# GAT softmax in chunks of 16 steps with a running maximum, and graph convolutions that gather each edge tile once

### Which function is being tuned?

```python
def gcn_conv(x, src, dst, ew, W, b, n):          # self-loops appended to src, dst
    x = x @ W
    deg = segment_sum(ew, dst)
    dinv = where(deg > 0, rsqrt(deg), 0)
    norm = dinv[src] * ew * dinv[dst]
    return segment_sum(norm[:, None] * x[src], dst) + b

def gat_conv(x, src, dst, W, a_src, a_dst, b):    # self-loops appended to src, dst
    h = (x @ W).reshape(n, H, C)
    es = einsum('nhc,hc->nh', h, a_src)[src]
    ed = einsum('nhc,hc->nh', h, a_dst)[dst]
    e = leaky_relu(es + ed, 0.2)
    m = segment_max(e, dst)
    p = exp(e - m[dst])
    z = segment_sum(p, dst)
    return segment_sum(h[src] * (p / z[dst])[:, :, None], dst) + b
```

### What does the change do?

In the convolutions the gather goes once over the 784 tiles (782, padded) into a ring of 32, in place of once for each of the 832 steps. TensorE reads the ring slot of each step from a table, eight registers for eight steps; GpSimd reads a register before every eighth gather, waits for the matmuls that used the slots, and passes on what has landed three gathers later. The preparation makes the three tables.

In the attention stages the stage that weighs all edges first is gone. A table row now holds, for each head, its features, its source term and its destination term, so the gathered rows bring the source term along. Per-edge masks and destination terms are written to DRAM as a record for each step and head, and read back in chunks of 16 steps. For each chunk, while the 16 steps before are multiplied and added, VectorE finds the maxima inside a chunk's steps, carries a running maximum across steps, and shifts the scores; ScalarE exponentiates them and places the two columns of weights in the gathered rows; TensorE makes the small transposes between. When the maximum of the node in progress grows from one chunk to the next, one instruction rescales its block of `acc`. ScalarE scales the rows in both attentions (one instruction of 256 columns for a step in the second), and all VectorE work is laid out without loops. The scatter of node terms moves into the projection stages. Self-loops leave the steps: the batch-norm stage multiplies a node's own row by its weight on GpSimd and adds it on VectorE, and the tail stage does it with one more VectorE instruction for a block.

```diff
+RINGT = 32
+LAG = 3
+TILES = -(-ET // HALF) * HALF
+def stage_aggregate(nc, k, name, table, acc, weights, side=None):
...
-                def gather(i, first):
-                    for h in range(2):
-                        pool.wait_ge(idx_ready, 2 * i + h + 1)
-                        pool.sem_inc(slot_free, 1)
-                        for j in range(HALF):
-                            if not first:
-                                pool.wait_ge(multiplied, 2 * HALF * (i - 1) + HALF * h + j + 1)
-                                pool.sem_inc(slot_free, 1)
-                            nc.gpsimd.indirect_dma_start(
-                                out=rows[:, h, j, 0:D], out_offset=None, in_=table,
-                                in_offset=bass.IndirectOffsetOnAxis(ap=idx[:, h, j:j + 1], axis=0),
-                            ).then_inc(gathered[h * HALF + j], 16)
-                gather(0, True)
-                with nc.gpsimd.Fori(1, PASSES) as i:
-                    gather(i, False)
+                def land(t):
+                    pool.wait_ge(gathered[t % RINGT], 16 * (t // RINGT + 1))
+                    pool.sem_inc(landed, 1)
+                for t in range(TILES):
+                    if t >= RINGT and t % HALF == 0:
+                        done = pool.value_load(k.tile_done[0:1, (t - RINGT) // HALF:(t - RINGT) // HALF + 1], min_val=1, max_val=STEPS + 2)
+                        pool.wait_ge(multiplied, done)
+                        pool.sem_inc(freed, 1)
+                    nc.gpsimd.indirect_dma_start(
+                        out=rows[:, t % RINGT, :], out_offset=None, in_=table,
+                        in_offset=bass.IndirectOffsetOnAxis(ap=k.tile_src[:, t:t + 1], axis=0),
+                    ).then_inc(gathered[t % RINGT], 16)
+                    if t >= LAG:
+                        land(t - LAG)
+                for t in range(TILES - LAG, TILES):
+                    land(t)
...
                 def products(i, first, with_side):
                     for h in range(2):
+                        s = 2 * HALF * i + HALF * h
+                        _, slots = nc.values_load_multi_w_load_instructions(
+                            k.step_slot[0:1, bass.ds(s, HALF)], engines=(mybir.EngineType.PE,), min_val=0, max_val=RINGT - 1,
+                            skip_runtime_bounds_check_because="a slot is a tile's number in five bits")
+                        need = pe.value_load(k.step_need[0:1, bass.ds(2 * i + h, 1)], min_val=1, max_val=TILES)
                         pe.wait_ge(hot_ready, 2 * i + h + 1)
+                        pe.wait_ge(landed, need)
                         for j in range(HALF):
-                            s = 2 * HALF * i + HALF * h + j
-                            if heads:
-                                pe.wait_ge(scaled_ready, heads * s + heads)
-                            else:
-                                pe.wait_ge(gathered[h * HALF + j], 16 * (i + 1))
                             if not first or h * HALF + j >= BANKS:
-                                pe.wait_ge(added, s - BANKS + 1)
-                            nc.tensor.matmul(part[j % BANKS][:, 0:width], hot[:, h, j, :], scaled[:, h, j, :],
+                                pe.wait_ge(added, s + j - BANKS + 1)
+                            nc.tensor.matmul(part[j % BANKS][:, 0:D], hot[:, h, j, :],
+                                             rows[:, bass.ds(slots[j], 1), :].rearrange("p a d -> p (a d)"),
                                              start=True, stop=True).then_inc(multiplied, 1)
...
+        def scatter(pool, done):
+            for b in range(NB):
+                pool.wait_ge(done, b + 1 + RING)
+                nc.gpsimd.indirect_dma_start(
+                    out=node_dram, out_offset=bass.IndirectOffsetOnAxis(ap=k.start_idx[:, b:b + 1], axis=0),
+                    in_=esd[:, b, :], in_offset=None, bounds_check=SPAD * P - 1, oob_is_err=False).then_inc(sent, 16)
+            pool.wait_ge(sent, 16 * NB)
...
+CHUNK = 16
+RINGC = 4
+SLOTS = RINGC * CHUNK
 G = 8
...
+GROUPS = -(-STEPS // G)
+CHUNKS_OF_STEPS = GROUPS * G // CHUNK
+RECORD = 5 * P + 1
+NEVER = -2.0 ** 100
...
-                def find(n):
-                    h = n % 2
-                    dve.wait_ge(lane_in[h], 16 * (n // 2 + 1))
-                    for g in range(z.sets):
...
+                        last = nc.vector.tensor_scalar(hot[:, n % 2, j, :], k.iota[:, :], k.lane[:, G * n + j:G * n + j + 1], None, ALU.is_equal)
                     last.then_inc(hot_ready, 1)
...
+                def correct(c, blk):
+                    dve.wait_ge(loss_spread, c)
+                    dve.wait_ge(added, CHUNK * c)
+                    to = acc[:, bass.ds(blk, 1), 0:ROW].rearrange("p a (h w) -> p a h w", w=W)
+                    nc.vector.scalar_tensor_tensor(out=to, in0=x_loss.unsqueeze(1).unsqueeze(3).to_broadcast([P, 1, H, W]), scalar=1.0, in1=to,
+                                                   op0=ALU.add, op1=ALU.mult).then_inc(corrected, 1)
+                    dve.wait_ge(corrected, c)
+                def add_parts(n, between):
                     s = G * n
                     _, blocks = nc.values_load_multi_w_load_instructions(
-                        k.step_blk[0:1, bass.ds(s, G)], engines=(mybir.EngineType.DVE,), min_val=0, max_val=NB - 1,
+                        k.step_blk[0:1, s:s + G], engines=(mybir.EngineType.DVE,), min_val=0, max_val=NB - 1,
                         skip_runtime_bounds_check_because="a step's block lies in the blocks of its edge tile")
+                    if s and s % CHUNK == 0:
+                        correct(s // CHUNK, blocks[0])
                     for j in range(G):
                         dve.wait_ge(multiplied, s + j + 1)
-                        if not (isinstance(s, int) and s + j == 0):
+                        if s + j:
                             dve.wait_ge(added, s + j)
...
+                        to = acc[:, bass.ds(blocks[j], 1), 0:ROW]
+                        nc.vector.tensor_tensor(to, to, bank[j % BANKS][:, 0:ROW].unsqueeze(1), ALU.add).then_inc(added, 1)
+                        between(j)
+                make_hot(0)
+                make_hot(1)
+                local_maxima(0)
+                across_steps(0)
+                shift_scores(0)
                 side.dve_start(dve)
...
+                dve.wait_ge(zeroed, 1)
+                for c in range(NC):
+                    more = c + 1 < NC
+                    def in_first(j):
+                        if more and j == 2:
+                            local_maxima(c + 1)
+                        if more and j == 6:
+                            across_steps(c + 1)
+                    def in_second(j):
+                        if more and j == 1:
+                            shift_scores(c + 1)
+                    add_parts(2 * c, in_first)
+                    if more:
+                        make_hot(2 * c + 2)
+                    add_parts(2 * c + 1, in_second)
+                    if more:
+                        make_hot(2 * c + 3)
+                    if c <= side.LAST:
+                        side.dve(dve, c, c)
                 side.dve_end(dve)
...
+                for g in range(SG):
+                    for at, m, w in ((2 * P, reset, P + 1), (3 * P + 1, first_mask, P), (4 * P + 1, last_mask, P)):
+                        sp.dma_start(pieces[g, :, :, at:at + w], m[:, g, :].unsqueeze(1).to_broadcast([P, H, w])).then_inc(rec_out[g], 16)
+                for g in range(SG):
+                    sp.wait_ge(rec_made, g + 1)
+                    sp.dma_start(pieces[g, :, :, 0:2 * P], made[:, g % 2, :, :, :].rearrange("p h t e -> p h (t e)")).then_inc(rec_out[g], 16)
+                    if g + 2 < SG:
...
+                for s in range(G * GROUPS):
+                    if s >= SLOTS and s % 4 == 0:
+                        pool.wait_ge(multiplied, s - SLOTS + 4)
+                    nc.gpsimd.indirect_dma_start(out=rows[:, s % SLOTS, :], out_offset=None, in_=table,
+                                                 in_offset=bass.IndirectOffsetOnAxis(ap=k.src_idx[:, s:s + 1], axis=0)
+                                                 ).then_inc(gathered[s // CHUNK % RINGC], 16)
...
+                few = k.ident[0:PP, 0:PP]
+                def turn_es(c):
+                    pe.wait_ge(gathered[c % RINGC], 16 * CHUNK * (c // RINGC + 1))
+                    if c:
+                        pe.wait_ge(placed, c)
+                    if c > 1:
+                        pe.wait_ge(corrected, c - 1)
+                    nc.tensor.transpose(x[0:PP, 0:P], own(c)[:, :, W - 2], k.ident[:, :]).then_inc(es_turned, 1)
+                def turn_strip(c):
+                    pe.wait_ge(local_done, c + 1)
+                    first = rec[:, c % RB, 3 * P + 1:4 * P + 1]
+                    for t, col in enumerate((upto[:, P - 1:P], local[:, 0:1], first[:, P - 1:P], first[:, 0:1])):
```

(156 more changed lines are left out.)

828 lines of the change are left out of this document (295 added, 533 removed).

### What does the profiler show before the change?

One profiled execution on the slowest core, in us unless ns is written; L12 is line 12 of the kernel. 1 busy time (PEld: TensorE's weight loads), 2 busy tenths in 40 slices (PEclk: granted clock), 3 DMA queues, 4 the chain that ended last, 5 costly groups with the idle time before them and its releaser, 6 DMA issues. The chain is left out here.

```text
span 7119.1 us, 98100 instructions
## 1 busy us (share of the span) xinstructions
PE 5256.3 (74%) x22047; PEld 3213.8 (45%) x22048; DVE 4095.7 (58%) x11801; ACT 1787.2 (25%) x6868; POOL 3874.5 (54%) x3929
## 2 busy tenths in 40 slices
PE   8388888879999986995664767666446566577499
PEld 7344444443333355663463333334434444434366
DVE  9655555555555555334597666666777777554010
ACT  0023323210000012221003888887000100022122
POOL 0177777727777742221377777772667777700322
PEclk9788888775555577997897988887558788788799
DMA  4133333323333332333433444442634544320321
GB/s 159 50 106 111 110 111 111 101 82 104 104 104 104 104 101 98 73 73 100 115 96 93 121 122 122 120 122 73 166 112 131 157 138 131 112 76 25 113 33 24
DMA packets 420683, 731.14 MB, mean 103 GB/s; under 512 B 104167, under 2 KB 281811, under 8 KB 418480
## 3 DMA queue, kind: packets, MB, share of 16 engines
q0 software_dynamic: 195808, 477.71, 24.9%
q1 hardware_dynamic: 224304, 246.62, 11.2%
q10 hardware_dynamic: 288, 4.00, 0.2%
HBM read 607.95 MB, written 108.43 MB: 101 GB/s over the span
## 5 line engine op out<-in xcount | busy, mean ns | idle before, releaser
L423 POOL DMA_INDIRECT conv_rows<-table,conv_idx x1664 | 1593.1, 957 | 714.1 <-issue 409.6
L480 PE MATMUL conv_part<-conv_rows,conv_hot 128*128 128x256 f32 x3328 | 1600.8, 594 | 259.2 <-DMA conv_rows<-table,conv_idx 182.9
L2347 PE MATMUL gat_bank<-gat_rows,gat_arena 128*128 128x260 f32 (+1 forms) x3328 | 1215.5, 500 | 663.1 <-DVE acc L2175 318.6
L2254 POOL DMA_INDIRECT gat_rows<-table,gat_idx x1496 | 1432.7, 958 | 455.8 <-issue 453.4
L523 DVE TENSOR_TENSOR acc<-acc,conv_part 128x256 f32 x1664 | 699.8, 421 | 946.6 <-PE conv_part L480 825.2
L480 PEld LDWEIGHTS conv_part<-conv_rows,conv_hot 128*128 128x128 f32 x3328 | 726.5, 263 | 1125.8 <-DVE acc L523 736.6
L2347 PEld LDWEIGHTS gat_bank<-gat_rows,gat_arena 128*128 128x128 f32 x3328 | 690.9, 238 | 1159.0 <-DVE acc L2175 392.7
L2175 DVE TENSOR_TENSOR acc<-acc,gat_bank 128x260 f32 (+1 forms) x1664 | 705.6, 424 | 578.3 <-PE gat_bank L2347 345.7
L2384 ACT ACTIVATE gat_rows<-gat_rows,gat_arena 128x64 f32<-128x64 f32 x3328 | 805.7, 335 | 151.1 <-DMA gat_rows<-table,gat_idx 140.1
L2300 PE MATMUL gat_bank<-gat_arena 128*128 128x100 bf16 (+1 forms) x6360 | 312.6, 215 | 222.2 <-DVE gat_arena L2035 222.2
L508 DVE TENSOR_SCALAR conv_hot<-iota,lane,weight 128x128 f32<-128x128 f32 x1664 | 446.0, 351 | 0.0
(11 more groups left out here) (556 smaller groups left out, 6785.3 us busy)
## 6 DMA issues: line engine op xcount, KB each, us to landing
gat_arena<-lanes SPq DMA_DIRECT2D x146, 320.0 KB
conv_rows<-table,conv_idx POOLq DMA_INDIRECT x1664, 2.8
gat_rows<-table,gat_idx POOLq DMA_INDIRECT x1496, 2.8
table<-acc SPq DMA_DIRECT2D x21, 896.0 KB
experts_w<-in_L_ffn_w SPq DMA_DIRECT2D x16, 1024.0 KB
gat_arena<-xn_rows SPq DMA_DIRECT2D x98, 128.0 KB, 3.0
gat_arena<-table SPq DMA_DIRECT2D x98, 128.0 KB, 2.2
experts_x<-slots SPq DMA_DIRECT2D x8, 1032.0 KB
```

The source lines that it names most:

```text
L423: nc.gpsimd.indirect_dma_start(out=rows[:, h, j, 0:D], out_offset=None, in_=table, in_offset=bass.IndirectOffsetOnAxis(ap=idx[:, h, j:j + ...
L480: nc.tensor.matmul(part[j % BANKS][:, 0:width], hot[:, h, j, :], scaled[:, h, j, :], start=True, stop=True).then_inc(multiplied, 1)
L2254: nc.gpsimd.indirect_dma_start(out=rows[:, slot, j, 0:D], out_offset=None, in_=table, in_offset=bass.IndirectOffsetOnAxis(ap=at_idx, axis= ...
L2347: nc.tensor.matmul(bank[j % BANKS][:, 0:WIDTH], hot[:, g % 2, j, :], rows[:, g % RG, j, :], start=True, stop=True).then_inc(multiplied, 1)
```

### What were the times without the change?

| what | before |
|---|---|
| time, median of 3 runs | 7117.72 us |
| the profiled execution's own time | 7120.81 us |
| its span | 7119.1 us |
| PE, DVE, ACT, POOL busy | 5256.3, 4095.7, 1787.2, 3874.5 us |
| convolution 0: first to last gather, about | 362 to 1410 us |
| convolution 1: about | 1535 to 2590 us |
| attention 0: picking of source terms begins | 3498 us |
| attention 0: 832 steps | 3867 to 4888 us |
| batch norm and projection | 4894 to 4998 us |
| attention 1: picking, then 832 steps | 5027 to 5236, then to 6259 us |
| DMA_INDIRECT conv_rows (gathers) | x1664, 957 ns each, 300 ns of issue between |
| DMA_INDIRECT gat_rows (gathers) | x1664, 958 ns each (x1496), 1131 (x168) |

### What happened to the run time?

Faster: a run takes 3.3% less time than it did.

The changed kernel takes 6880.24 us, the median of 4 runs (6873.9 to 6888.79); the kernel before took 7114.43 us beside it (7107.03 to 7122.63). The ratio is 0.9671, interval 0.9655 to 0.9688: 234 us or 3.3% faster.

A forecast was written before the change was run, and what follows sets the result against it. POOL's gathers were taken to bound the convolutions and VectorE the changed attention steps. From 7118 us, 100 off for convolutions, 80 off for attentions and 75 added elsewhere gave 7013, with stalls 7040 us; range 6830 to 7290.

The forecast's parts named there:

- The convolutions: Both convolutions: POOL sets the pace at 1.25 us a gather; 784 gathers instead of 832 take 100 us off both together.
- The step that failed: Attention steps: a chunk of 16 takes 24 us in attention 0 and 22.5 in attention 1, above POOL's 20.
- the softmax's small instructions: VectorE in an attention chunk: about 22 mostly dependent instructions, 0.2 to 0.5 us each with the handover, about 7 us.
- The reservation: Convolution 1: TensorE at the low clock has a floor of 1.16 to 1.2 us a step, holding the gain to about 50.
- What stands before the first step: Attention preparation: VectorE's picking and scans, some 370 and 225 us, lie on the path; replacements cost 90 and 60 us.
- The slower steps: Attention steps: added chunk work makes VectorE the pace, 1250 us for attention 0 and 1170 for attention 1.
- VectorE as the only pace: Attention steps: VectorE, at 24 us a chunk in attention 0 against POOL's 20, becomes the pace.
- stalls in both attentions: Attention chunks: some stalls where engines hand a chunk round, 27 us, taking the sum from 7013 to 7040 us.
- The side costs: Outside the attention steps: about 35 us more in batch norm, 25 in the tail, 15 in preparation and first projection, together 75.
- The sum: Whole kernel: 7118 - 100 - 80 + 75 = 7013 us, and 7040 us with some stalls.

### Why was the prediction right in direction and wrong in size?

**The outcome.** The kernel went from 7114.43 to 6880.24 us, 234 us faster; the forecast was 7040 us, 78 faster. The main cause is that the two attentions no longer weigh all edges before their first step: the first add came 114 and 63 us after an attention began, against 376 and 269, which is 468 us. The softmax now done inside the steps gave 299 of them back. The convolutions, with one gather for each of 784 tiles in place of 832 steps, gave 112 us more.

**The step that failed.** It is the length of a chunk of 16 steps in the changed attentions: forecast 24 and 22.5 us, measured 22.7 and 21.3. VectorE's own work in it was put too high, above all the softmax's small instructions (7 us forecast, 5.0 measured), and the waits for matmuls, about half of them due to ScalarE's order, were left out of it. The chunks alone were forecast 131 us too long.

**The convolutions: right in pace and size.** The step said that GpSimd sets the pace with 1.25 us a gather and that 100 us come off. They gave 112 us; with the old ones put back the time rose by 113 us to 6993.68, and with 48 unused gathers added to each it rose by 126 us to 7006.66. The reservation that TensorE at its low clock would hold convolution 1 back to 50 us did not come to bear: its steps, from first to last add, fell from 1051.4 to 990.1 us, the full 61. The granted clock there was 0.77 and no longer 0.53, so no run shows whether the low clock would have held it back. The stage gained less than its steps, 52.6 us, since the first add comes 8.6 us later: TensorE now waits for the tiles of eight steps before its first matmul. The Trainium skill, on the page "DMA: Bandwidth & Descriptors", section "SWDGE vs HWDGE vs iDMA", says that GpSimd computes the descriptors of its DMAs in software; the trace agrees, with 0.95 us of GpSimd for a gather of 128 rows and the same 957 ns before and after.

**What stands before the first step: right in sum, not in its reason.** The step put the cost on VectorE's picking and scans, 370 and 225 us. The first add of attention 1 really came 269 us in, since the 225 us ended with the picking and not with the first add. And with the picking nearly gone, the old kernel fell by 198 us only, to 6914.52: GpSimd's 49 scatters, and weight gathers queued behind 64 and 104 row gathers, held the first add at 207 and 232 us. The change also moved the scatters into the projections, dropped the single-column, segment and weight gathers, and starts row gathers after seven small ones. Of what replaced it, 90 and 60 us were forecast and 114 and 63 measured; in attention 0, 45 us of that is VectorE waiting for node terms whose load SyncE issued behind 21 writes of masks.

**The slower steps: the mechanism was right, the chunk was mis-sized.** The forecast was that the maxima on VectorE make a chunk of 16 steps 24 and 22.5 us long, 1250 and 1170 us in all. The steps took 1181 and 1108 us, 22.7 and 21.3 a chunk. In the mean of attention 0's chunks, from the fifth on, the terms were:

| VectorE in a chunk of attention 0 | forecast, us | measured, us |
|---|---|---|
| small instructions of the softmax (about 22; 21 in the trace) | 7 | 5.0 |
| 16 adds, each with 0.21 us behind it where nothing fills the gap | 10.2 | 9.0 |
| further waits of the adds for matmuls | none | 2.3 |
| 16 one-hot matrices | 3.4 | 3.2 |
| side work | 2.7 | 2.2 |
| rescaling, with its wait | 0.6 | 1.0 |

The largest miss is that of the small instructions, forecast at 0.2 to 0.5 us each with the handover: the handover between them is 0.03 us. All of VectorE's own work was 3.5 us a chunk too high, and waits of 2.3 us made up for a good part of that. That the softmax is the cause was shown by leaving it out of all chunks but the first: the time fell by 289 us to 6591.23, and the steps were back at GpSimd's 80 gathers in 100 us.

**VectorE as the only pace: incomplete.** One third of that price was ScalarE's order. In attention 0 it stood 6.2 us a chunk for the running maximum with seven rows unscaled, and the last matmuls of the chunk then waited for it. With all sixteen rows scaled first and nothing else altered, the kernel took 6784.76 us, 95 less, and VectorE's waits for matmuls fell from 194 to 93 us and from 136 to 97. The forecast had set 27 us aside for stalls in both attentions, on top of its chunks. The Trainium skill, on the page "PSUM — Partial Sum Buffer", section "Engine vs sequencer instructions", says that ScalarE's queue is strictly first in, first out. The run agrees: an exponential of four numbers held back rows that needed nothing from it.

**The side costs: one forecast too low, two too high.** Batch norm was forecast at +35 us, for own rows and scatters at GpSimd's pace, and took +52.2. Most of it is VectorE's own work: 196 instructions of 64 columns divide and add the own rows, 57.4 us, where 49 of 256 columns took 17.2 before. VectorE waits only 6.5 us for GpSimd's products, and 10 of the 49 scatters, with their landing, come after the last projected block: from VectorE's last instruction to the next stage it is 30 us, against 19 before. The tail was forecast at +25 us and took +3.9. Preparation and first projection were forecast at +15 us; the whole stretch from the middle stage to attention 0, where that projection lies, lost 16.1 instead; 14 of them lie between VectorE's last instruction of the projection and its first of the next stage, 31.6 us before and 17.2 after. No run shows why that wait is shorter.

**The sum.** The profiled executions differ by 243.5 us, the forecast by 78. Of the 165 us between them the convolutions gave 12, attention 0 gave 49, attention 1 gave 40, the tail 21, preparation and projection 31, the stalls that were added for round trips 27, less 17 for batch norm; 2 or 3 us are rounding and what lies elsewhere. In the attentions the chunks were forecast 69 and 62 us too long and the preparations 24 and 3 us too short, and 19 us that were counted to the old attention 1 lie ahead of it. Nearly all the errors leaned the same way, so they added up.

### What carries over to other kernels?

When a stage is to be removed, look for the second queue behind the first: here picking was worth 198 us alone, and 468 us together with all else that stood ahead of the first step, less what replaced it. Count the DMAs of the engine that writes their descriptors; where it sets the pace, one gather less was worth 1.25 us, and a ring of 32 in place of 16 changed next to nothing. In an in-order queue, try to put work that waits for another engine behind work that doesn't: here that one line was worth 95 us.

### What was not expected of the hardware?

The granted clock of TensorE in convolution 1 rose from 0.53, mostly the level of 1.2 GHz, to 0.77, a mixture of it and 2.4 GHz, with the same 80 gathers in 100 us, and the time didn't move by it: with 48 extra gathers in each, the changed convolution 1 took 1049.8 us from first to last add at 0.76, and the old one 1051.4 at 0.53. With the old convolutions put back it was 0.57 in the same window. The old loop starts a step's matmuls (two records) when its rows have landed, and the records show TensorE 92.51% busy in that window. The new one waits for the tiles of eight steps at once and runs them in a burst, here TensorE in the changed kernel:

```profile
1997.55 5.40 PE L472 MATMUL conv_part<-conv_rows,conv_hot 128*128 x16 [2.18 <-POOLq L431]
2007.78 5.40 PE L472 MATMUL conv_part<-conv_rows,conv_hot 128*128 x16 [4.82 <-POOLq L431]
```

In the changed kernel eight steps (16 records) take 5.40 us, then TensorE is idle for 4.82 us, and still it has the higher clock. The engine that was busier by the records was the slower clocked one: in this window a record lasts 692 ns in the mean before and 526 ns in the changed kernel, so part of the busy share came with the low clock. TensorE didn't set the pace in either kernel. What makes the clock rise was not tried.

The second surprise is an add into `acc` that follows another by 0.64 us (0.43 and 0.21 idle), while dependent instructions of similar size on the softmax's tiles follow each other by 0.03 us. The adds read PSUM and address `acc` through a register; which of the two makes the gap, if either, was not tried. The side work's reciprocal and the multiply that follows it stand 0.18 us apart in about half of the old attention 0's chunks and 0.03 us in the changed kernel, so such a gap isn't peculiar to the adds.
